# A diagonal recurrence whose first x block is fetched a stage earlier, with its short diagonals in another form and its last addition in three pieces

## The chip, the cores and the metric

The kernel runs on one core of a Trainium2 chip. The metric is the device time of one execution in microseconds; three executions of the kernel before stand beside one execution with the hardware profiler on. TensorE is called PE in the profile, VectorE DVE, ScalarE ACT, GpSimd POOL and SyncE SP; all of them, and the DMA queues that they issue to, run at once and meet only at semaphores.

## The reference, cut to what matters

Two layers work on `x` of shape (4, 128, 128, 128): image, row, column, channel. The first adds a convolution layer with a gated scan to `x`. The second normalises the result and runs a two-dimensional LSTM over it, whose output is added to `x` again:

```python
def col_step(carry, cols):          # one cell (i, j) of every image
    h_l, c_l = carry                # left neighbour; h_u, c_u is the upper one
    f0 = sigmoid(pf0 + h_u @ uf0)
    f1 = sigmoid(pf1 + h_l @ uf1)
    hsum = h_u + h_l
    it = sigmoid(pi + hsum @ ui)
    ot = sigmoid(po + hsum @ uo)
    cp = tanh(pc + hsum @ uc)
    c = f0 * c_u + f1 * c_l + it * cp
    h = ot * tanh(c)
...
x = x + L0(group_norm(x))
x = x + L1(group_norm(x))           # L1: the recurrence over all rows and columns
```

A cell needs its upper and its left neighbour, so the 255 anti-diagonals of the 128 x 128 grid must follow one another, while the cells of one diagonal, and the four images, are independent.

## The kernel before, in words

Three stages run one after the other, each in a block of its own whose engines all meet at its end. Stage 1 does the convolutions. Stage 2 (L520 to L844) forms the first layer's output image by image (b = 0 to 3) and gathers the statistics of the second norm, `ln`. Image b - 1 is written to `out` in 16 stores (L724), which ACT issues while image b is computed; the last image stays in SBUF in `x2_last` (called `skewed_last` in the profile). The end of stage 2 is a short chain for `ln` over PE, DVE and POOL, whose last instruction is L695 on POOL.

Stage 3 (L881 on) is the recurrence. Diagonal d has n = 128 - |127 - d| cells in an image. Where n is at most 10 (`MERGED`) a diagonal is one step k with all four images; else it is two steps of two images each, and one step's engines work while the other's wait. A step's chain is:

- PE (L1089, L1097): bias and x products of five gates into PSUM ahead of time, then the products of h of the diagonal before.
- ACT: sigmoid of f0, f1 and i together (L1173), tanh of the candidate (L1177, L1180), sigmoid of o (L1183); x to f16 for three steps ahead (L1159).
- DVE: `kept` (L1214), `kept_sum` (L1219), `new` (L1225), `cell` (L1232); then after ACT's tanh of the cell (L1191) the new h.

h is held as f32 in `h_rows` and as two f16 parts, high and low, in `h_split`. There are three forms of handing h on. In the direct form (L1242) the high part is written first, straight from the product, then `h_rows` (L1251), then the low part (L1263); PE multiplies each gate with both neighbours' parts, 24 matmuls, of which i is complete after the 20th. In the summed form `h_rows` is written first, the high part is rounded from it (L1254), then the low part (L1263), then DVE adds the neighbours' parts into `hsum` (L1278), and PE does 6 matmuls for f0 and f1 and 9 on `hsum` for i, c and o. In the whole form (n of 73 to 92) f32 is multiplied. `summed(k)` chooses by the size of the next diagonal: before, the summed form serves sizes of at most 10 and of over 72.

Diagonals are grouped in blocks of eight (`ROWS`), 32 in all, the last of seven (d = 248 to 254). For each block SP loads x from `out` and `x2_last` into one of three slots `xhat` (`load`, L1023, four DMAs: L1034, L1037), ACT normalises it in place with `ln` (L1154) at rows 1 to 4 of the block before, and after the block's last h POOL adds `h_rows` (one of two slots) to `out` in DRAM with an accumulating DMA (L1068). Row 0 of block blk waits for the addition of block blk - 2, since it reuses its slot. SP's order at the start is load(0), load(1), four stores of `x2_last` to `out` of 2 MB each (L1043), load(2) and so on; POOL's first addition waits for those stores (`x2_stored`). In the second half of the diagonals POOL also clears columns of `h_rows` (L1056).

At the start of stage 3 DVE clears both `cell`, both `h_split` and `hsum` (L1201) and sets `ones` (L1202), POOL clears both `h_rows` (L1073), and ACT loads its table (shown at L1161) and then waits for the x of block 0.

Of the kernel before, what the change touches and what calls it, by code (L numbers as in the profile page):

```python
# [26 lines left out]
F32 = mybir.dt.float32  # L27
# [492 lines left out]
def stage2(nc, keep, ln, conv, stats, x_res, w_out, b_out, group_mean, out, x2_last):  # L520

    with ExitStack() as ctx:
# [47 lines left out]
        by_scalar = sem("by_scalar")  # L570
        bias_ready = sem("bias_ready")
        folded = sem("folded")
        image_stats = sem("image_stats")
# [48 lines left out]
        def _(sp):  # L622
# [7 lines left out]
            for n in range(B * CHUNKS):  # L630
                b, chunk = divmod(n, CHUNKS)
                s = n % RING
                if n >= RING:
                    wait_until_used(sp, n - RING, 0)
                    wait_until_used(sp, n - RING, 1)
                sp.dma_start(h_in[s][:], conv[:, chunk * CHUNK:(chunk + 1) * CHUNK, b, :]).then_inc(h_loaded[s], 16)
                if b == IN_PLACE:
                    continue
                sp.dma_start(x_in[s][:], x_res[b, :, chunk * CHUNK * TILES:(chunk + 1) * CHUNK * TILES]
                             ).then_inc(x_loaded[s], 16)  # L640

        @block.tensor
# [56 lines left out]
        def _(act):  # L699
# [7 lines left out]
            for n in range(B * CHUNKS):  # L707
# [27 lines left out]
                act.wait_ge(folded, b + 1)  # L735
                if b == B - 1:
                    break
            for image, images in enumerate((2, 1)):
# [142 lines left out]
def stage3(nc, prepared, ln, x2_last, out):  # L881
# [10 lines left out]
    with ExitStack() as ctx:  # L892
# [6 lines left out]
        w_split, w_bias, bias, ps_scale = prepared["w_split"], prepared["w_bias"], prepared["bias"], prepared["ps_scale"]  # L899
        w_full = prepared["w_full"]  # L900
        ones = sb("ones", [P, 2 * HW], BF16)
# [16 lines left out]

        states_clear = sem("states_clear")
        x2_loaded = [sem(f"x2_loaded{s}") for s in range(X2_SLOTS)]  # L920
        x2_stored = sem("x2_stored")
# [29 lines left out]
        def x_row(k):  # L951

            d, b0, b1 = steps[k]
            i0, n = diagonal(d)
            return xhat[d // ROWS % X2_SLOTS][:, d % ROWS, b0:b1, i0:i0 + n]

# [5 lines left out]
        def summed(k):  # L962

            d = steps[k][0] + 1
            return d < DIAGS and not MERGED < diagonal(d)[1] <= DIRECT

# [55 lines left out]
        def _(sp):  # L1022
            def load(blk):  # L1023
                d0, rows = blocks[blk]
                c0, c1 = span(blk)
                s = blk % X2_SLOTS
                if blk >= X2_SLOTS:
                    sp.wait_ge(x_lo_ready, last_of_block(blk - X2_SLOTS) + 1)
# [9 lines left out]

            load(0)
            load(1)  # L1040
            for q in range(4):
                r0, r1 = q * HW // 4, (q + 1) * HW // 4
                sp.dma_start(out[:, B - 1, r0:r1, :].rearrange("c r i -> c (r i)"), x2_last[:, r0 * HW:r1 * HW]  # L1043
                             ).then_inc(x2_stored, 16)
            for blk in range(2, len(blocks)):
                load(blk)

        @block.gpsimd
        def _(pool):
# [7 lines left out]

            def add_rows(blk):
                d0, rows = blocks[blk]
                s = blk % H_SLOTS  # L1060
                r0 = d0 % HW
                pool.wait_ge(h_done, h_at(last_of_block(blk)))
                if blk == 0:
                    pool.wait_ge(x2_stored, 64)
                if blk >= HW // ROWS:
                    turned = blk - HW // ROWS
                    pool.wait_ge(h_added[turned % H_SLOTS], 16 * (turned // H_SLOTS + 1))
                pool.dma_start(out[:, :, r0:r0 + rows, :].rearrange("c b r i -> c b (r i)"),  # L1068
                               h_rows[s][:, :, 0:rows].rearrange("p b r i -> p b (r i)"), accum_op=ALU.add
                               ).then_inc(h_added[s], 16)  # L1070

            for s in range(H_SLOTS):
                pool.memset(h_padded[s][:], 0.0).then_inc(h_cleared, 1)  # L1073
            for blk in range(len(blocks)):
                if blk >= HW // ROWS:
                    clear_left(blk)
                add_rows(blk)
            for s in range(H_SLOTS):
                pool.wait_ge(h_added[s], 16 * sum(blk % H_SLOTS == s for blk in range(len(blocks))))

        @block.tensor
        def _(pe):
            pe.wait_ge(states_clear, 1)
            for k, (d, b0, b1) in enumerate(steps):
# [33 lines left out]
                prev = h_split[(d + 1) % 2]  # L1118
                if before[k] is not None:
                    pe.wait_ge(h_done, high_at(before[k]))  # L1120
# [25 lines left out]
        def _(act):  # L1146
            def normalise(blk, b):
# [3 lines left out]
                s = blk % X2_SLOTS  # L1151
                act.wait_ge(x2_loaded[s], 16 * B * (blk // X2_SLOTS + 1))
                x = xhat[s][:, 0:rows, b, c0:c1]
                act.activation(x, x, ACT.Identity, bias=ln[:, 0, b:b + 1], scale=ln[:, 1, b:b + 1]  # L1154
# [40 lines left out]
        def _(dve):  # L1195
# [3 lines left out]

            for t in (cell[0], cell[1], h_split[0], h_split[1], hsum):  # L1200
                dve.memset(t[:], 0.0)  # L1201
            dve.memset(ones[:], 1.0).then_inc(states_clear, 1)  # L1202
            for k in range(AHEAD):
# [62 lines left out]
            def h_sums(k):  # L1266
# [7 lines left out]
                elif summed(k):  # L1274
# [4 lines left out]
                                      split[:, :, b0:b1, 1 + j0:1 + j0 + m], ALU.add).then_inc(sums_done, 1)  # L1279

            kept_parts(0)
            for k, (d, _, _) in enumerate(steps):
# [26 lines left out]
def build(nc, out, x_tiles, toeplitz, x_res, skewed_x, corner_x, corner_kernels, w_out, b_out, group_mean, identity, lstm_w, lstm_b, lstm_b_row):  # L1309
# [3 lines left out]
    with ExitStack() as ctx:  # L1313
        ln = ctx.enter_context(nc.sbuf_tensor("ln", [P, 2, B], F32))
        kept = kept_buffers(nc, ctx)
        x2_last = ctx.enter_context(nc.sbuf_tensor("skewed_last", [P, S_LEN], F32))
        stage1(nc, kept, skewed_x, x2_last, x_tiles, toeplitz, corner_x, corner_kernels, identity, lstm_w, lstm_b, lstm_b_row, conv, stats)
        stage2(nc, kept, ln, conv.rearrange("q (h ph) (b t) -> (q h) ph b t", h=2, b=B), stats, x_res,
               w_out, b_out, group_mean, out, x2_last)
# [106 lines left out]
```

## Time and profile before

| what | us |
|---|---|
| three executions: median (lowest to highest) | 2035.3 (2034.33 to 2038.38) |
| the profiled execution, its own time | 2036.65 |
| its span, first to last instruction | 2034.8 |
| stage 3, from its first instruction to the end | 765.2 to 2034.8 |
| last h written | 2021.14 |

The busy shares of the page are means over the whole span; stage 3 holds 1270 of the 2035 us. What a change at its start or its end is worth is read from the order of instructions there. A time in a row is counted from the start of the span; a name in brackets behind an instruction says how long its engine had been idle and what ended that.

### The profile page before, as it was taken

What the parts mean: (1) busy time and instruction counts of PE and PEld (TensorE: products, weight loads), DVE (VectorE), ACT (ScalarE), POOL (GpSimd) and SP (SyncE); (2) the same over time, 40 slices, a digit from 0 to 9 for tenths busy, and PEclk for the clock granted to TensorE, in tenths of its full rate; (3) what the DMA queues carried; (4) which work ended last, traced back from release to release, by engine and by line L of the source; (5) the groups of instructions that cost most, each with busy time, mean ns of one, the idle gap of its engine ahead of it and who ended that gap; (6) DMA issues with size and microseconds to landing.
All of it is one profiled execution on the core that took longest, in us unless ns stands there. A gap on an engine that the chain in (4) does not pass through costs nothing.

```text
span 2034.8 us, 50237 instructions
## 1 busy us (share of the span) xinstructions
PE 1839.5 (90%) x20185; PEld 1405.1 (69%) x20185; DVE 1668.2 (82%) x4904; ACT 1303.6 (64%) x2931; POOL 295.5 (15%) x386
## 2 busy tenths in 40 slices
PE   6999999998678774899999999999999999999984
PEld 2444444443223324789999989988899899999873
DVE  4899988876687764788887899999999987888874
ACT  2777676766314424677777767666666677777763
POOL 3344343432111111000000000000000000000000
PEclk9999999999799985899999999999999999999995
DMA  7677878663889989665634333333322334335446
GB/s 303 260 284 275 314 285 307 258 250 130 286 321 385 384 307 234 115 121 96 115 74 76 79 81 84 84 81 79 73 49 59 67 76 86 68 59 106 70 84 114
DMA packets 220091, 334.73 MB, mean 164 GB/s; under 512 B 134352, under 2 KB 171600, under 8 KB 215248
## 3 DMA queue, kind: packets, MB, share of 16 engines
q1 hardware_dynamic: 196048, 239.49, 35.6%
q0 software_dynamic: 16896, 66.85, 17.9%
q10 hardware_dynamic: 6912, 25.17, 3.1%
q8 instruction: 158, 2.59, 0.5%
q14 instruction: 77, 0.63, 0.1%
HBM read 188.68 MB, written 133.96 MB: 159 GB/s over the span
## 4 chain that ended last, share of the span: by engine, by line
PE 27%; DVE 25%; ACT 5%; issue 3%; SPq 1%; POOL 0%; DMA 0%; DVEq 0%; ACTq 0%
PE gates_ps L1089 19%; DVE kept L1214 5%; ACT tanh_c L1191 4%; DVE cell L1232 4%; DVE h_rows L1251 3%; PE gates_ps L1114 3%; DVE h_split L1263 3%; DVE kept_sum L1219 3%; PE gates_ps L1097 3%; DVE new L1225 3%; PE gates_ps L1110 2%; DVE hsum L1278 2%; DVE h_split L1254 2%; SPq L1034 1%; DVE h_split L1242 1%
## 5 line engine op out<-in xcount | busy, mean ns | idle before, releaser
L1089 PE MATMUL gates_ps<-x_split,gate_w_split 128*128 128x26 f16 (+48 forms) x7350 | 525.0, 222 | 15.2 <-issue 12.1
L1089 PEld LDWEIGHTS gates_ps<-x_split,gate_w_split 128*128 128x128 f16 x7350 | 457.9, 98 | 21.6 <-issue 12.6
L274 PE MATMUL conv_ps<-x_in,toep 128*128 128x512 f32 x1024 | 459.7, 602 | 8.9 <-POOL x_in L253 8.3
L1089 PE MATMUL gates_ps<-h_split,gate_w_split 128*128 128x22 f16 (+44 forms) x6942 | 398.9, 208 | 44.0 <-DVE h_split L1254 23.3
L1089 PEld LDWEIGHTS gates_ps<-h_split,gate_w_split 128*128 128x128 f16 x6942 | 340.4, 98 | 61.5 <-DVE h_split L1254 25.1
L274 PEld LDWEIGHTS conv_ps<-x_in,toep 128*128 128x128 f32 x1024 | 190.2, 191 | 231.7 <-issue 219.3
L1191 ACT ACTIVATE tanh_c<-cell 128x36 f32<-128x36 f32 (+31 forms) x490 | 154.9, 316 | 286.5 <-DVE cell L1232 286.1
L1173 ACT ACTIVATE gates<-gates_ps,ps_scale 128x108 f32<-128x108 f32 (+31 forms) x490 | 287.1, 586 | 78.3 <-PE gates_ps L1089 50.4
L1214 DVE TENSOR_TENSOR kept<-gates,cell 128x72 f32<-128x72 f32 (+31 forms) x490 | 213.5, 436 | 67.0 <-ACT gates L1173 63.1
L310 ACT ACTIVATE gate<-conv_ps 64x1024 f32<-64x1024 f32 x128 | 130.4, 1019 | 169.7 <-PE conv_ps L274 168.5
L1068 POOL DMA_DIRECT2D out<-h_rows x32 | 38.9, 1215 | 1200.6 <-DVE h_rows L1251 898.2
L1097 PE MATMUL gates_ps<-ones,gate_w_bias 65*128 65x28 bf16 (+62 forms) x2100 | 201.7, 219 | 6.2 <-DVE ones L1202 5.3
L372 DVE TENSOR_TENSOR prod<-conv_ps,gate 64x1024 f32<-64x1024 f32 x128 | 156.1, 1220 | 57.5 <-ACT gate L310 54.4
L1251 DVE TENSOR_TENSOR h_rows<-gates,tanh_c 128x36 f32<-128x36 f32 (+31 forms) x490 | 145.1, 296 | 55.5 <-ACT tanh_c L1191 45.3
L1183 ACT ACTIVATE gates<-gates_ps,ps_scale 128x36 f32<-128x36 f32 (+31 forms) x490 | 182.3, 372 | 0.0
L1180 ACT ACTIVATE cand<-gates_ps,gate_bias,ps_scale 128x82 f32<-128x82 f32 (+29 forms) x350 | 169.7, 485 | 0.0
L253 POOL TENSOR_SCALAR x_in<-x_in,shift_scale 128x1152 f32<-128x1152 f32 x128 | 166.1, 1312 | 6.8 <-POOL shift_scale L248 6.8
L1089 PE MATMUL gates_ps<-hsum,gate_w_split 128*128 128x186 f16 (+42 forms) x1449 | 153.8, 250 | 7.2 <-DVE hsum L1278 1.9
L1232 DVE TENSOR_TENSOR cell<-kept_sum,new 128x36 f32<-128x36 f32 (+31 forms) x490 | 146.2, 298 | 16.9
L1159 ACT CAST x_split<-xhat 128x36 f16<-128x36 f32 (+31 forms) x490 | 151.0, 309 | 0.0
L1097 PEld LDWEIGHTS gates_ps<-ones,gate_w_bias 65*128 65x128 bf16 x2100 | 142.2, 98 | 11.3 <-DVE ones L1202 5.4
L1198 DVE TENSOR_TENSOR x_split<-xhat,x_split 128x36 f16<-128x36 f32 (+31 forms) x490 | 142.9, 292 | 3.1 <-ACT x_split L1159 3.1
(122 smaller groups left out, 2319.0 us busy)
## 6 DMA issues: line engine op xcount, KB each, us to landing
x_in<-x_tiles SPq DMA_DIRECT2D x32, 2312.0 KB, 8.8
out<-h_rows POOLq DMA_DIRECT2D x31, 2048.0 KB, 14.0
conv_scratch<-soft SPq DMA_DIRECT2D x32, 1024.0 KB, 5.2
h_in<-conv_scratch SPq DMA_DIRECT2D x64, 512.0 KB, 7.2
xr_in<-x_res SPq DMA_DIRECT2D x48, 512.0 KB, 8.9
toep<-toeplitz SPq DMA_DIRECT2D x32, 512.0 KB, 3.6
out<-skewed ACTq DMA_DIRECT2D x32, 512.0 KB, 7.2
out<-skewed_last ACTq DMA_DIRECT2D x16, 512.0 KB, 7.3
```

The source lines that it names most:

```text
L253: op = pool.tensor_scalar(xs, xs, shift_scale[s][:, 0, b:b + 1], shift_scale[s][:, 1, b:b + 1], ALU.add, ALU.mult)
L274: mm = pe.matmul(conv_ps[m % CONV_RING][:, bb * TILES:(bb + 2) * TILES], toep[g % TOEP_SLOTS][:, c, right, :], rhs, start=(right == 0), st ...
L372: dve.tensor_tensor(prod[g % 2][main, c // 2], conv_ps[m % CONV_RING][main], gate[c // 2][main], ALU.mult).then_inc(prod_done, 1)
L1089: return pe.matmul(gate_ps[g], w_split[:, w_half, part, GATES.index(g), :], rhs, start=start, stop=stop, skip_group_check=True)
L1097: pe.matmul(columns(ps[k % 2][:, PS_SLOT[g], :], k), w_bias[0:BIAS_ROWS, q * P:(q + 1) * P], columns(ones[0:BIAS_ROWS], k), start=(g != "f ...
L1173: act.activation(gates[s][:, 0:3, 0:cols], ps[s][:, 0:3, 0:cols], ACT.Sigmoid, scale=ps_scale[:, 0:1]).then_inc(act_done, 1)
L1180: act.activation(columns(cand[s], k), columns(ps[s][:, PS_SLOT["c"], :], k), ACT.Tanh, bias=bias[:, NSIG:NSIG + 1], scale=ps_scale[:, 0:1] ...
L1183: act.activation(columns(gates[s][:, 3], k), columns(ps[s][:, PS_SLOT["o"], :], k), ACT.Sigmoid, scale=ps_scale[:, 0:1]).then_inc(act_done, 1)
L1191: act.activation(packed(tanh_c[s], k), cell[d % 2][:, b0:b1, 1 + i0:1 + i0 + n], ACT.Tanh).then_inc(act_done, 1)
L1214: dve.tensor_tensor(packed(kept[k % 2], k), packed(gates[k % 2][:, 0:2], k), up_left, ALU.mult).then_inc(cell_done, 1)
L1232: dve.tensor_tensor(cell[d % 2][:, b0:b1, 1 + i0:1 + i0 + n], packed(kept_sum[k % 2], k), packed(new[k % 2], k), ALU.add).then_inc(cell_do ...
L1251: dve.tensor_tensor(h_here(k), o, t, ALU.mult).then_inc(h_done, H_STEP if whole(k) else 1)
```

## The change

1. The x of block 0 is a tile of its own, `x_first` (128 partitions x 8 x 4 x 8). In stage 2 SP waits for the 48 stores of images 0 to 2 and loads three images of it from `out`; ACT copies the fourth. Stage 3 has no load(0) any more. Since slot 0 of `xhat` is free, load(1), load(2) and load(3) are all issued ahead of the four stores of `x2_last`.
2. `summed(k)` is true only where the next diagonal has over 72 cells; for at most 10 the direct form takes the place of the summed one. That concerns d = 0 to 8 and d = 244 to 253, each with one chain to the next diagonal: 19.
3. The last block's addition is split in rows 0 to 3, 4 to 5 and 6, each issued when its own diagonals are done.
4. POOL clears `h_split` ahead of `h_rows`; DVE sets `ones` first, then clears `cell`; `hsum` is not cleared.

```diff
@@ stage 2, SP
+            for image, images in enumerate((2, 1)):
+                sp.wait_ge(stored[image], 16 * STORES * images)
+            for b in range(B - 1):
+                sp.dma_start(keep["x_first"][:, :, b], out[:, b, 0:T, 0:T]).then_inc(first_loaded, 16)
+            sp.wait_ge(first_loaded, 16 * (B - 1))
@@ stage 2, ACT, after the last fold
+                    act.copy(keep["x_first"][:, :, b],
+                             skewed[image][:, 0:T * HW].rearrange("p (r i) -> p r i", i=HW)[:, :, 0:T])
@@ stage 3
-            return d < DIAGS and not MERGED < diagonal(d)[1] <= DIRECT
+            return d < DIAGS and diagonal(d)[1] > DIRECT
...
-            load(0)
-            load(1)
+            for blk in range(1, X2_SLOTS + 1):
+                load(blk)
             for q in range(4):
...
-            for blk in range(2, len(blocks)):
+            for blk in range(X2_SLOTS + 1, len(blocks)):
                 load(blk)
@@ POOL
+            def pieces(blk):
+                rows = blocks[blk][1]
+                return [(0, rows)] if blk + 1 < len(blocks) else [(0, 4), (4, 6), (6, rows)]
...
-                pool.wait_ge(h_done, h_at(last_of_block(blk)))
+                pool.wait_ge(h_done, h_at(last_step_of[d0 + z - 1]))
...
+            for s in range(2):
+                pool.memset(h_split[s][:], 0.0).then_inc(split_cleared, 1)
             for s in range(H_SLOTS):
                 pool.memset(h_padded[s][:], 0.0).then_inc(h_cleared, 1)
...
-                add_rows(blk)
+                for a, z in pieces(blk):
+                    add_rows(blk, a, z)
@@ PE
-                if before[k] is not None:
+                if before[k] is None:
+                    pe.wait_ge(split_cleared, 2)
+                else:
                     pe.wait_ge(h_done, high_at(before[k]))
@@ ACT
+                if blk:
+                    act.wait_ge(x2_loaded[s], 16 * B * (blk // X2_SLOTS + (s > 0)))
+                    x = xhat[s][:, 0:rows, b, c0:c1]
+                else:
+                    x = x_first[:, :, b]
@@ DVE
-            for t in (cell[0], cell[1], h_split[0], h_split[1], hsum):
+            dve.memset(ones[:], 1.0).then_inc(states_clear, 1)
+            for t in cell:
                 dve.memset(t[:], 0.0)
-            dve.memset(ones[:], 1.0).then_inc(states_clear, 1)
```

## Rows read from the trace of the kernel before

**Rows 1.** The page: span, and the chain that ended last by engine.

```profile
span 2034.8 us, 50237 instructions
PE 27%; DVE 25%; ACT 5%; issue 3%; SPq 1%; POOL 0%; DMA 0%; DVEq 0%; ACTq 0%
```

**Rows 2.** Timeline where stage 3 begins: start, us, engine, instruction, idle before it.

```profile
765.20 1.65 SPq L1034 DMA_DIRECT2D xhat<-out  x3
765.20 6.97 POOL L1073 MEMSET h_rows<- 128x4097 f32 x2 [0.49 <-POOLq L522]
765.20 1.28 ACT L1161 ACT_TABLE_LOAD   x1 [5.15 <-PEq L522]
...
769.74 1.43 ACT L1154 ACTIVATE xhat<-xhat,ln 128x64 f32<-128x64 f32 x4 [3.26 <-DMA xhat<-skewed_last]
...
774.04 0.17 DVE L1251 TENSOR_TENSOR h_rows<-gates,tanh_c 128x4 f32<-128x4 f32 x1 [0.19 <-ACT tanh_c L1191]
```

**Rows 3.** Windows: us, busy (instructions) by engine, PE clock, DMA share, GB/s.

```profile
752.00:764.70 12.70, 5.62 (x10) 2.37 (x10) 6.57 (x11) 2.82 (x9) 1.92 (x5) 0.72 0.01 5
...
2005.00:2007.00 2.00, 0.85 (x20) 0.71 (x21) 1.21 (x8) 0.31 (x3) 0.37 (x1) 0.50 0.96 96
2007.00:2016.40 9.40, 4.72 (x126) 3.96 (x122) 5.36 (x33) 3.68 (x19) 0.00 (x0) 0.50 1.03 204
...
2025.50:2033.50 8.00, 0.00 (x0) 0.00 (x0) 0.00 (x0) 0.00 (x0) 0.00 (x0) 0.50 1.03 202
```

**Rows 4.** Timeline: the summed form, from d = 8 and from d = 249.

```profile
795.07 0.20 DVE L1251 TENSOR_TENSOR h_rows<-gates,tanh_c 128x36 f32<-128x36 f32 x1 [0.20 <-ACT tanh_c L1191]
796.39 0.36 ACT L1173 ACTIVATE gates<-gates_ps,ps_scale 128x120 f32<-128x120 f32 x1 [1.36 <-PE gates_ps L1089]
...
2008.34 0.19 DVE L1251 TENSOR_TENSOR h_rows<-gates,tanh_c 128x24 f32<-128x24 f32 x1 [0.20 <-ACT tanh_c L1191]
2008.80 0.46 PE L1089 MATMUL gates_ps<-h_split,gate_w_split 128*128 128x20 f16 x6 [1.25 <-DVE h_split L1254]
...
2009.62 0.31 ACT L1173 ACTIVATE gates<-gates_ps,ps_scale 128x60 f32<-128x60 f32 x1 [1.31 <-PE gates_ps L1089]
```

**Rows 5.** Timeline: the direct form at d = 9, PE idle before it; and with 42 columns.

```profile
799.71 0.21 DVE L1242 TENSOR_TENSOR h_split<-gates,tanh_c 128x40 f16<-128x40 f32 x1 [2.01 <-ACT tanh_c L1191]
799.97 0.82 PE L1089 MATMUL gates_ps<-h_split,gate_w_split 128*128 128x22 f16 x24 [2.95 <-DVE h_split L1242]
800.78 0.32 ACT L1173 ACTIVATE gates<-gates_ps,ps_scale 128x66 f32<-128x66 f32 x1 [1.10 <-PE gates_ps L1089]
...
834.15 1.01 PE L1089 MATMUL gates_ps<-h_split,gate_w_split 128*128 128x42 f16 x24
835.12 0.37 ACT L1173 ACTIVATE gates<-gates_ps,ps_scale 128x126 f32<-128x126 f32 x1
```

**Rows 6.** Timeline: the load of block 2, the first addition, d = 16.

```profile
774.31 20.62 SPq L1034 DMA_DIRECT2D xhat<-out  x3
795.92 1.45 POOL L1068 DMA_DIRECT2D out<-h_rows  x1 [23.76 <-DVE h_split L1263]
799.00 0.55 ACT L1154 ACTIVATE xhat<-xhat,ln 128x192 f32<-128x192 f32 x1 [1.78 <-DMA xhat<-skewed_last]
822.56 0.19 DVE L1251 TENSOR_TENSOR h_rows<-gates,tanh_c 128x34 f32<-128x34 f32 x1
```

**Rows 7.** Timeline of the last blocks: additions of blocks 30 and 31, last h.

```profile
2003.46 1.21 POOL L1068 DMA_DIRECT2D out<-h_rows  x1 [21.86 <-DVE h_split L1254]
2020.97 0.17 DVE L1251 TENSOR_TENSOR h_rows<-gates,tanh_c 128x4 f32<-128x4 f32 x1 [0.27 <-ACT tanh_c L1191]
2021.84 1.23 POOL L1068 DMA_DIRECT2D out<-h_rows  x1 [16.47 <-DVE h_rows L1251]
```

**Rows 8.** DMA issues: KB each, median us from issue to landing.

```profile
out<-h_rows POOLq DMA_DIRECT2D x31, 2048.0 KB, 14.0
```

**Rows 9.** Waits over the span: us in total, times, longest.

```profile
PE gates_ps L1089 <- issue: 20.4, 14, 2.8
```

More of the change, by code:

```diff
@@ L571, in stage2 @@
         bias_ready = sem("bias_ready")
+        first_loaded = sem("first_loaded")
         folded = sem("folded")
@@ L899, in stage3 @@
         w_split, w_bias, bias, ps_scale = prepared["w_split"], prepared["w_bias"], prepared["bias"], prepared["ps_scale"]
-        w_full = prepared["w_full"]
+        w_full, x_first = prepared["w_full"], prepared["x_first"]
         ones = sb("ones", [P, 2 * HW], BF16)
@@ L919, in stage3 @@
         states_clear = sem("states_clear")
+        split_cleared = sem("split_cleared")
         x2_loaded = [sem(f"x2_loaded{s}") for s in range(X2_SLOTS)]
@@ L954, in x_row @@
             i0, n = diagonal(d)
+            if d < ROWS:
+                return x_first[:, d, b0:b1, i0:i0 + n]
             return xhat[d // ROWS % X2_SLOTS][:, d % ROWS, b0:b1, i0:i0 + n]
@@ L1026, in load @@
                 s = blk % X2_SLOTS
-                if blk >= X2_SLOTS:
+                if blk > X2_SLOTS:
                     sp.wait_ge(x_lo_ready, last_of_block(blk - X2_SLOTS) + 1)
@@ L1056, in clear_left, with add_rows @@
                 pool.memset(h_rows[s][:, :, :, i0:i1], 0.0).then_inc(h_cleared, 1)
-            def add_rows(blk):
-                d0, rows = blocks[blk]
+            def pieces(blk):
+                rows = blocks[blk][1]
+                return [(0, rows)] if blk + 1 < len(blocks) else [(0, 4), (4, 6), (6, rows)]
+            def add_rows(blk, a, z):
+                d0 = blocks[blk][0]
                 s = blk % H_SLOTS
                 r0 = d0 % HW
-                pool.wait_ge(h_done, h_at(last_of_block(blk)))
+                pool.wait_ge(h_done, h_at(last_step_of[d0 + z - 1]))
                 if blk == 0:
@@ L1067, in add_rows @@
                     pool.wait_ge(h_added[turned % H_SLOTS], 16 * (turned // H_SLOTS + 1))
-                pool.dma_start(out[:, :, r0:r0 + rows, :].rearrange("c b r i -> c b (r i)"),
-                               h_rows[s][:, :, 0:rows].rearrange("p b r i -> p b (r i)"), accum_op=ALU.add
+                pool.dma_start(out[:, :, r0 + a:r0 + z, :].rearrange("c b r i -> c b (r i)"),
+                               h_rows[s][:, :, a:z].rearrange("p b r i -> p b (r i)"), accum_op=ALU.add
                                ).then_inc(h_added[s], 16)
+            for s in range(2):
+                pool.memset(h_split[s][:], 0.0).then_inc(split_cleared, 1)
             for s in range(H_SLOTS):
@@ L1076, in _ @@
                     clear_left(blk)
-                add_rows(blk)
+                for a, z in pieces(blk):
+                    add_rows(blk, a, z)
             for s in range(H_SLOTS):
-                pool.wait_ge(h_added[s], 16 * sum(blk % H_SLOTS == s for blk in range(len(blocks))))
+                pool.wait_ge(h_added[s], 16 * sum(len(pieces(blk)) for blk in range(s, len(blocks), H_SLOTS)))
         @block.tensor
@@ L1151, in normalise @@
                 s = blk % X2_SLOTS
-                act.wait_ge(x2_loaded[s], 16 * B * (blk // X2_SLOTS + 1))
-                x = xhat[s][:, 0:rows, b, c0:c1]
+                if blk:
[3 more added lines that the diff above has]
+                    x = x_first[:, :, b]
                 act.activation(x, x, ACT.Identity, bias=ln[:, 0, b:b + 1], scale=ln[:, 1, b:b + 1]
@@ L1279, in h_sums @@
                                       split[:, :, b0:b1, 1 + j0:1 + j0 + m], ALU.add).then_inc(sums_done, 1)
+            dve.wait_ge(split_cleared, 2)
             kept_parts(0)
@@ L1317, in build @@
         stage1(nc, kept, skewed_x, x2_last, x_tiles, toeplitz, corner_x, corner_kernels, identity, lstm_w, lstm_b, lstm_b_row, conv, stats)
+        kept["x_first"] = ctx.enter_context(nc.sbuf_tensor("x_first", [P, T, B, T], F32))
         stage2(nc, kept, ln, conv.rearrange("q (h ph) (b t) -> (q h) ph b t", h=2, b=B), stats, x_res,
```

## The prediction

> **What bounds the kernel now.** I read the page first, then the timeline where stage 3 begins and ends, then windows for what the DMA moves there. No engine alone is the bound: the chain that ended last runs 27% on PE, 25% on DVE and 5% on ACT, that is from engine to engine, one diagonal after another [rows 1]. The change touches that chain in three places only. At its start, ACT has its table at 765.20 + 1.28 = 766.48 and then stands 3.26 us for the x of block 0 [rows 2]. In 19 short diagonals, each one single step, nothing overlaps and every instruction between one h and the next sigmoid counts [rows 4]. At its end, the last h is written at 2021.14, and the remaining 13.7 us of the span are POOL's issue at 2021.84 and a transfer that moves data until 2033.5, with every engine idle [rows 3, 7]. The long diagonals between are untouched.
>
> **Start (a).** The wait of 3.26 us [rows 2] goes: x_first is complete before stage 2 ends. What hides its fetch: in the last 12.7 us of stage 2 the DMA share is 0.01 [rows 3], so the stores for which SP waits are through and the queues empty; the same three loads plus the fourth took from 765.20 to 769.74, 4.5 us, in stage 3 [rows 2]. They end some 8 us ahead of the stage's end; without that cover they would cost up to 4.5. Nothing is queued on SP behind its wait in stage 2. ACT's additional copy of 64 elements lies beside the chain for ln, where ACT is busy 2.82 of 12.7 us. What is late next: ACT normalises from 766.48 on, and the chain from there to the first h (769.74 to 774.04, 4.30 us) stays, so h of d = 0 comes at 770.8. POOL's clearing must be through by then: 3.5 us for each `h_rows` [rows 2], whose rate, 4097 elements in 3.5, makes 0.45 for each `h_split` of 520 words (with its issue I take 1.0 for both). So the first `h_rows` is clear at 769.7, 1.1 us early, and it would cost if POOL needed 2.1 for the two. DVE saves three memsets that were already under ACT's wait: nothing. **Saved: 3.2** (2.0 to 3.3).
>
> **Short diagonals (b).** Summed form, from the start of h to the sigmoid of the next step: 1.32 from d = 8 (795.07 to 796.39) and 1.28 from d = 249 [rows 4]. In it lie two DVE instructions ahead of the low part and one behind it, then the first 3 of 9 matmuls. Direct form: the high part starts where h started; PE starts 0.26 later, and the sigmoid 0.81 after PE with 22 columns, 0.97 with 42 [rows 5]. That sums to 1.07 and 1.23. PE has 9 more matmuls (24 for 15), 20 of them ahead of the sigmoid, and they are in those 0.81; the low part is ready before the 17th, as in rows 5. So a link saves 1.32 - 1.23 = 0.1 near ten cells and 1.28 - 1.07 = 0.2 near six; below that the columns fall to 4 and it is 0.2 to 0.3. I take 0.2 for the nine links of the head: **1.8** (1.0 to 2.4), and for the three from d = 244 to 247, which are of seven to eleven cells: **0.4** (0.3 to 0.6). The seven after them do not count, see (d).
>
> **Block 2's load (c).** SP's load(2) is issued behind four stores of 2 MB; its three DMAs hold SP 20.62 us from 774.31 on, and ACT, in order, stands 1.78 us for it at 799.00 with the tanh of d = 9 behind it [rows 6]. After, load(2) and load(3) go ahead of the stores; the wait goes and I see no other on ACT. **Saved: 1.8** (0 to 2.0, the lower end if the wait only turns into one of the next paragraph's).
>
> **Last addition (d).** Block 30 is issued at 2003.46 and done moving at 2016.4, 12.94 us for eight rows; block 31 at 2021.84 and 2033.5, 11.66 for seven [rows 3, 7]. The difference gives 1.28 us a row and 12.94 - 8 x 1.28 = 2.7 fixed, of which 1.2 is POOL's issue, and part shows as the first 2 us at 96 GB/s against 204 after [rows 3]. Rows 0 to 3 are ready with d = 251, three diagonals ahead of the last h, that is while block 30 still moves: its end at 2016.4 is 4.7 before the last h. So the queue is fed without a gap, compute no longer sets the end, and what remains is block 30's end plus seven rows. Without any cost for a piece: 2016.4 + 7 x 1.28 = 2025.4. With all of the 2.7 for each of three, one behind the other: 2033.5, as now. I take a cost near the lower end, 0.8 in sum, since issue and first bytes of a piece lie under the piece before: 2026.2, **saved: 7.3** (0 to 8.1). Compute would be there in time: the last h at 2021.14 less 7 x 0.2, the issue (0.7 until it starts, 1.2 long), its row 1.3, makes 2022.9 even without what is saved earlier. Its slack of 3.3 is also why the seven last links are not counted.
>
> The Trainium skill, in DMA: Bandwidth & Descriptors, section Anatomy of one DMA, SWDGE (gpsimd) path, has a fixed cost of about 2.0 us for each DMA, mostly the confirmation that the last byte has landed, and speaks against splitting. By that figure two more DMAs would cost an estimated 4.0 and the sum would be 3.2 smaller than mine; the trace's own fixed part, 2.7, agrees with its size but doesn't show how much of it overlaps.
>
> **Sum.** 3.2 + 1.8 + 1.8 + 0.4 = 7.2 ahead of block 30's issue, and 7.3 at the end: 14.5 us. The profiled execution took 2036.65, of which the span is 2034.8; this makes 2022.1 for a profiled one. The median of the three runs is 1.35 lower, so I forecast 2035.3 - 14.5 = **2020.8**. A difference of 0.2%, 4.1 us, is about what a measurement of this kernel can tell from none.
>
> **Rivals.**
>
> *Block 0's addition becomes a wait.* SP issues one load more ahead of the stores, 2 to 3 us by [rows 2], so POOL's first addition, now at 795.92, moves to some 798.5 and lands 14.0 later [rows 6, 8], at 812.5. Diagonal 16 needs its slot; its h, now at 822.56, would come at 822.56 - 6.8 = 815.8. The margin is 3.3 us, less than two diagonals. If the stores are slower by more than that, the head gives back 1 to 4 us: some 2023.5. For it: margin small. Against: no such wait now. Chance 0.17.
>
> *The pieces run one after the other.* All 2.7 us for each: the end saves nothing, 7.2 is left: 2028.1. For it: the trace has no two additions in flight at once. Against: POOL waits for nothing between them. Chance 0.13.
>
> *Slower: a piece costs by its packets.* Each addition has a packet for each of 512 partition and image pairs, whatever its rows. If a packet took as long with 512 B as with 4 KB, every piece would need the 11.4 us (2005.0 to 2016.4) of block 30: the end is 2016.4 + 34.2 + 1.3 - 7.2 = 2044.7 on the span's scale, 9.9 slower: 2045.2. It decides from 8.1 us a piece on. Against: seven rows take a whole row's share, 1.28, less than eight. Chance 0.04.
>
> *PE's stalls move.* PE stood 14 times, 20.4 us in sum, at most 2.8, for nothing that the profile shows [rows 9]. The 171 more matmuls shift where they fall; one or two more or longer ones cost 3 to 6, and as many fewer give it: 2025 or 2017. Chance 0.12 for such a loss. The Trainium skill, in Runtime: NRT & Kernel Launch, section Instruction fetch mechanics, says that an engine's instructions are fetched in blocks of 256 and the crossing is mostly hidden. If those stalls are such crossings, they are not hidden here: 2.8 us.
>
> **Chances and range.** The forecast (2017 to 2024.5) 0.54; addition of block 0 0.17; pieces in series 0.13; stalls 0.12; packets 0.04. From 2016 to 2029 leaves out the packets, part of the stalls, and sums with two rivals at once: 2 in 10. Faster than 2031.2 in all but the packets and rare doubles: 0.93; within 0.2% 0.03; slower 0.04.
>
> **What would show it.** Start: ACT's first L1154 right behind its table load, no idle; h of d = 0 near 770.8. Short diagonals: L1254 gone at them, PE x24, and 1.0 to 1.2 from h to sigmoid. Block 2: no idle for a DMA ahead of L1154. End: four additions without a gap in the DMA windows after block 30's issue, and from the last h to the span's end near 8 us instead of 13.7. I am wrong if the queue pauses between pieces, if the GB/s fall well under 204 in the last piece, or if DVE's h of d = 0 or of d = 16 waits for POOL or a DMA.

## Result, and the profile after

The changed kernel takes 2028.64 us in the median (2026.24 to 2030.7, 8 runs), the kernel before 2036.84 (2032.42 to 2040.72, 8 runs); the ratio is 0.9961, 95% interval 0.9948 to 0.9973. That is 8.2 us faster where 14.5 were forecast, and above the 2017 to 2024.5 that the forecast allowed for itself. The profiled execution spans 2026.9 us, against 2034.8 before.

Where does the difference lie? I measure each event from the first instruction of stage 3, 765.20 before and 763.84 after. (That start differs by some us between executions of one and the same kernel: it is at 767.36 in a second trace of the changed kernel, E5 below. So its 1.36 us are none of the change's.)

| event, us after stage 3's start | before | after | difference |
|---|---|---|---|
| h of d = 0 | 8.84 | 5.66 | -3.2 |
| h of d = 9 | 34.51 | 27.97 | -6.5 |
| h of d = 16 | 57.36 | 53.39 | -4.0 |
| addition of block 2 issued | 82.44 | 80.20 | -2.2 |
| of block 26 | 1134.68 | 1131.65 | -3.0 |
| of block 30 | 1238.26 | 1238.75 | +0.5 |
| from there to the end of the span | 31.34 | 24.31 | -7.0 |

The start, the short diagonals of the head and the load of block 2 gave 6.5 us of the 6.8 worked out. All of it was gone again when block 30 was issued: some 4 us between d = 9 and block 2, and 3.5 between blocks 26 and 30. (Half of that 3.5 is this one trace: from block 26 to block 30 it takes 107.1 us here, 105.2 in E5, and 103.6 before.) Only the 7.0 of the last addition reached the end.

The timeline of the changed kernel at the start answers to [rows 2]: ACT goes on right behind its table, and POOL's clearing is through at 772.62, needed by no one then.

```profile
763.84 1.28 ACT L1186 ACT_TABLE_LOAD   x1 [4.86 <-PEq L522]
...
765.14 1.43 ACT L1179 ACTIVATE x_first<-x_first,ln 128x64 f32<-128x64 f32 x4
...
769.50 0.18 DVE L1267 TENSOR_TENSOR h_split<-gates,tanh_c 128x4 f16<-128x4 f32 x1 [0.19 <-ACT tanh_c L1216]
769.58 0.16 DVE L1276 TENSOR_TENSOR h_rows<-gates,tanh_c 128x4 f32<-128x4 f32 x1
```

For h of d = 0 DVE waited for nothing but tanh, although the first `h_rows` was clear only at 769.16 (765.65 and half of 6.97), 0.4 us earlier; the memsets of `h_split` took 1.87 us, not the 1.0 that I had taken from the element count.

A short link answers to [rows 4] (d = 3 to 4; timeline of the changed kernel):

```profile
776.66 0.19 DVE L1267 TENSOR_TENSOR h_split<-gates,tanh_c 128x16 f16<-128x16 f32 x1 [0.19 <-ACT tanh_c L1216]
...
776.91 0.81 PE L1109 MATMUL gates_ps<-h_split,gate_w_split 128*128 128x20 f16 x24 [1.01 <-DVE h_split L1267]
...
777.71 0.31 ACT L1198 ACTIVATE gates<-gates_ps,ps_scale 128x60 f32<-128x60 f32 x1 [1.08 <-PE gates_ps L1109]
```

1.05 us from h to sigmoid where the sum had 1.07. From d = 0 to d = 8 the eight links took 19.6 us (769.50 to 789.10) for 21.0.

Then the loads, the stores and the first additions (changed kernel, SP and POOL; it answers to [rows 6]):

```profile
766.35 4.92 SPq L1046 DMA_DIRECT2D xhat<-out  x3
771.31 0.81 SPq L1049 DMA_DIRECT2D xhat<-skewed_last  x1
772.16 3.57 SPq L1046 DMA_DIRECT2D xhat<-out  x3
775.77 1.14 SPq L1049 DMA_DIRECT2D xhat<-skewed_last  x1
776.96 4.02 SPq L1055 DMA_DIRECT2D out<-skewed_last  x4
```
```profile
801.76 1.45 POOL L1085 DMA_DIRECT2D out<-h_rows  x1 [29.15 <-DVE h_rows L1276]
814.08 1.23 POOL L1085 DMA_DIRECT2D out<-h_rows  x1 [10.87 <-DVE h_split L1288]
```
```profile
817.23 0.19 DVE L1276 TENSOR_TENSOR h_rows<-gates,tanh_c 128x34 f32<-128x34 f32 x1 [2.26 <-DMA out<-h_rows]
```

The stores begin 13.1 us after the start of stage 3, not 5.6 (770.77 before), since the loads of blocks 2 and 3 took SP 5.7 and 4.7 us. The first addition is 7.2 us later, the second 6.3 us earlier, so that they follow one another with hardly a gap, and d = 16 waits 2.26 us for the first.

PE's waits for nothing shown, over the span (it answers to [rows 9]), and near the end from the timeline of PE:

```profile
PE gates_ps L1109 <- issue: 25.6, 16, 2.7
```
```profile
1963.65 0.39 PE L1109 MATMUL gates_ps<-h_split,gate_w_split 128*128 128x40 f16 x7 [2.15 <-issue]
1985.90 0.24 PE L1109 MATMUL gates_ps<-x_split,gate_w_split 128*128 128x24 f16 x3 [1.78 <-issue]
1991.84 0.34 PE L1109 MATMUL gates_ps<-x_split,gate_w_split 128*128 128x22 f16 x7 [2.31 <-issue]
```

They were 20.4 in 14 before. In what follows I call such a wait a stall, and sum the ones on the gate matmuls and the bias matmuls of stage 3: head (before 1000 us) 14.8 before and 17.1 after, end (after 1700 us) 6.5 and 10.6. Whoever counts PE's instructions between two of them finds a rule. Windows from stall to stall, of the changed kernel, columns as in [rows 3], PE's matmuls first and its weight loads second:

```profile
796.49:801.04 4.55, 3.63 (x129) 3.55 (x128) 2.75 (x23) 3.43 (x17) 0.00 (x0) 0.50 0.50 205
801.04:810.96 9.92, 7.26 (x256) 7.00 (x256) 6.59 (x50) 5.68 (x30) 1.45 (x1) 0.67 0.77 133
810.96:817.43 6.47, 3.78 (x128) 3.69 (x128) 2.30 (x17) 2.70 (x14) 1.23 (x1) 0.50 1.15 202
817.43:823.63 6.20, 4.08 (x129) 3.99 (x128) 4.47 (x32) 4.02 (x18) 0.00 (x0) 0.50 1.10 207
```

It is always 128 of each or a multiple, in the traces of both kernels: a stall can fall only each 256 instructions. Of the 17 in the changed kernel 15 fall while an addition moves, and the two at 796.49 and 801.04 while the stores of `x2_last` do. The stall that ends at 817.43 is 2.69 us long and so covers nearly all of DVE's wait of 2.26 us that ends at 817.23.

The trace also shows what PE stands for. The page has a DMA queue named instruction; first the kernel before, then the changed one (packets, MB, share):

```profile
q8 instruction: 158, 2.59, 0.5%
```
```profile
q8 instruction: 159, 2.61, 0.5%
```

That is one packet of 16384 bytes for each 256 of PE's matmuls and weight loads (2 x 20185 before, 2 x 20356 after). In the trace of the changed kernel each of the 17 stalled matmuls starts 2.2 to 2.5 us after the start of such a packet. The packet itself starts 0.8 us in the median (0.4 to 1.4) after the first matmul of the 256 before, where nothing else moves, and 3.7 us (3.1 to 4.3) after it while an addition moves (both in the first and last diagonals). So PE stands for its next 256 instructions, and beside an addition 256 of them take 6.2 to 6.5 us (four times in a row from 804.77 to 830.10), however short the chain is: what the chain saves there, the stall gets.

The end (changed kernel, POOL from the timeline, then windows; they answer to [rows 7] and the last of [rows 3]):

```profile
2002.59 1.21 POOL L1085 DMA_DIRECT2D out<-h_rows  x1 [23.72 <-DVE h_split L1288]
...
2012.64 1.23 POOL L1085 DMA_DIRECT2D out<-h_rows  x1 [8.15 <-DVE h_split L1288]
2016.82 1.22 POOL L1085 DMA_DIRECT2D out<-h_rows  x1 [2.96 <-DVE h_split L1288]
2018.99 1.21 POOL L1085 DMA_DIRECT2D out<-h_rows  x1 [0.95 <-DVE h_rows L1276]
```
```profile
2006.10:2015.30 9.20, 5.08 (x172) 4.82 (x173) 4.41 (x30) 3.41 (x19) 1.23 (x1) 0.50 1.07 211
2015.30:2025.60 10.30, 1.07 (x35) 0.90 (x31) 1.76 (x12) 1.32 (x8) 2.42 (x2) 0.50 1.12 177
```

The queue never empties. The pieces move 7 rows in some 10 us, 177 GB/s for 211 of the full block, and the span ends 8.2 us after the last h (2018.70) instead of 13.7.

### The profile page after: what moved, and what is told of

Its sections match the earlier page's. It is cut to its first block, busy times and chain, and to the rows that moved or that the text cites. A ratio compares the mean times of both kernels' runs of the same rounds, so it can differ in the third digit from the quotient of the medians.

```text
span 2026.9 us, 50563 instructions
## 1 busy us (share of the span) xinstructions
PE 1840.7 (91%) x20356; PEld 1412.4 (70%) x20356; DVE 1660.2 (82%) x4881; ACT 1303.3 (64%) x2932; POOL 298.9 (15%) x390
## 4 chain that ended last, share of the span: by engine, by line
PE 28%; DVE 25%; ACT 6%; issue 3%; POOL 0%; DVEq 0%; ACTq 0%
PE gates_ps L1109 20%; DVE kept L1239 5%; ACT tanh_c L1216 4%; DVE cell L1257 4%; DVE h_rows L1276 3%; PE gates_ps L1134 3%; DVE h_split L1288 3%; DVE kept_sum L1244 3%; PE gates_ps L1117 3%; DVE new L1250 3%; PE gates_ps L1130 2%; DVE hsum L1303 2%; DVE h_split L1279 2%; DVE h_split L1267 1%; ACT gates L1198 1%
## 5 line engine op out<-in xcount | busy, mean ns | idle before, releaser
L1109 PE MATMUL gates_ps<-x_split,gate_w_split 128*128 128x26 f16 (+48 forms) x7350 | 527.2, 223 | 17.4 <-issue 14.8
L1109 PE MATMUL gates_ps<-h_split,gate_w_split 128*128 128x20 f16 (+45 forms) x7284 | 408.0, 207 | 40.7 <-DVE h_split L1267 19.5
L1109 PEld LDWEIGHTS gates_ps<-h_split,gate_w_split 128*128 128x128 f16 x7284 | 350.7, 99 | 56.0 <-DVE h_split L1267 31.5
L1109 PE MATMUL gates_ps<-hsum,gate_w_split 128*128 128x186 f16 (+35 forms) x1278 | 145.8, 259 | 7.0 <-DVE hsum L1303 2.1
L1184 ACT CAST x_split<-xhat 128x36 f16<-128x36 f32 (+30 forms) x482 | 149.6, 310 | 0.0
L1250 DVE TENSOR_TENSOR new<-gates,cand 128x36 f32<-128x36 f32 (+31 forms) x490 | 142.2, 290 | 3.0 <-ACT cand L1202 3.0
```

Source lines behind the costliest of these rows:

```text
L1109: return pe.matmul(gate_ps[g], w_split[:, w_half, part, GATES.index(g), :], rhs, start=start, stop=stop, skip_group_check=True)
L1250: dve.tensor_tensor(columns(new[k % 2], k), columns(gates[k % 2][:, 2], k), columns(cand[k % 2], k), ALU.mult).then_inc(cell_done, 1)
```

## Experiments

All ratios are against the kernel before, run on the same chip in turn, with a 95% interval. Times after the start of stage 3 and stalls are from one trace each.

**E1, the short diagonals alone** (on the kernel before).

```diff
-            return d < DIAGS and not MERGED < diagonal(d)[1] <= DIRECT
+            return d < DIAGS and diagonal(d)[1] > DIRECT
```

> The kernel before with the direct form for short diagonals alone. My forecast's theory (a link saves 0.2 us, the end is set by the last h, so all 19 links count): 3.5 to 4.5 us faster, PE's stalls in sum as before (20 us). Rival, that the 171 more matmuls move PE's stalls: the head gains 1.6 us, but in the last forty diagonals PE's waits for nothing shown grow from 6.5 to about 10 us, so the sum is between 2 us faster and the same.

Measured: 2037.28, ratio 1.0009 (1.0000 to 1.0018). No gain. Block 30 is issued 2.9 us later after stage 3's start (1241.18 for 1238.26), the end from there is 1.7 shorter (29.66). The head's eight links save what they should, 1.5 us, and ACT then waits 2.85 us longer for block 2 at d = 9 (its timeline; 1.78 before):

```profile
802.58 0.55 ACT L1154 ACTIVATE xhat<-xhat,ln 128x192 f32<-128x192 f32 x1 [4.63 <-DMA xhat<-skewed_last]
```

The stalls of the end are 9.2 us, and seven of the nine stand before the same matmuls as the seven of the changed kernel. So the forms alone buy nothing: the head's part is swallowed by a transfer, and the end's is paid back in stalls.

**E2, the three pieces alone** (on the kernel before): the POOL part of the diff that defines `pieces` and `add_rows(blk, a, z)`, without the clearing.

> The kernel before with the last addition in three pieces alone. Theory: the queue is fed without a gap, 7.0 us faster (5.5 to 8), all of it after block 30's issue, and PE's stalls as before, since PE's instructions are the same. If part of the 7 us of the changed kernel came from elsewhere, or if pieces cost a fixed time each, 2 to 5.

Measured: 2029.98, ratio 0.9968 (0.9956 to 0.9980), 6.5 us faster. From block 30's issue to the end it is 24.61 us, block 30 itself at 1238.73 as before. This part is 6.5 of the 8.2 us; the three others together, 7.2 us by the sum, are left with some 1.7, and the intervals of the two ratios overlap.

**E3, all but the short diagonals** (on the changed kernel): the line of E1 the other way round.

> The changed kernel with the summed form for short diagonals again. PE's instruction order is that of the kernel before but for one wait. Theory of the moved stalls: stalls at the end of the run return to 6.5 us and the kernel is level with the changed one or up to 2 us faster, though it lacks the short links' gain; diagonal 16 still waits about 2 us for the addition of block 0. Rival, the stalls have nothing to do with PE's instruction positions: 3 to 4 us slower than the changed kernel.

Measured: 2028.16, ratio 0.9962 (0.9950 to 0.9975), level with the changed kernel. Stalls at the end 6.45 us, five of the six before the same matmuls as in the kernel before; the head's stay at 17.5. The wait that I expected at d = 16 did not come. The h of d = 16 comes 4.7 us earlier than before (52.66), and yet block 2 is issued 0.7 us later (83.12): stalls between them took it all. So the form is neutral in sum, and the head's larger stalls don't come from it. Which other part brings them is not shown; E6, with another order of the loads, has 16.5.

**E4, 49 more matmuls on PE** (on the changed kernel), where PE waits for x anyway.

```diff
             pe.wait_ge(states_clear, 1)
+            for _ in range(49):
+                pe.matmul(ps[0][:, 0, 0:4], w_bias[0:BIAS_ROWS, 0:P], ones[0:BIAS_ROWS, 0:4],
+                          start=True, stop=True, skip_group_check=True)
```

> The changed kernel with 49 additional tiny matmuls on PE (98 instructions with their weight loads) at the start of stage 3, where PE waits for x anyway; their result is overwritten. With the 162 instructions that the nine links of the head add they make 260, close to 256. Theory, that stalls come at fixed distances of 256 instructions and that their position against the additions decides: the stalls near the end come back to the places and the size of the kernel before (6.5 us for 10.6) and the kernel is 2 to 4 us faster than the changed one. Rival, position has nothing to do with it: same time as the changed kernel, within 1 us.

Measured: 2027.45, ratio 0.9961 (0.9949 to 0.9974): by time not to be told from the changed kernel. In the trace the end's stalls are 5.9 us for 10.6 and block 30 is issued 3.6 us earlier (1235.18), and the stalls stand where those of the kernel before do, two matmuls off. First the kernel before, then E4 (timeline of PE):

```profile
1963.83 0.41 PE L1089 MATMUL gates_ps<-h_split,gate_w_split 128*128 128x40 f16 x10 [1.75 <-issue]
1968.94 0.60 PE L1089 MATMUL gates_ps<-h_split,gate_w_split 128*128 128x38 f16 x14 [1.05 <-issue]
1990.69 0.42 PE L1089 MATMUL gates_ps<-x_split,gate_w_split 128*128 128x22 f16 x10 [1.55 <-issue]
```
```profile
1961.62 0.46 PE L1112 MATMUL gates_ps<-h_split,gate_w_split 128*128 128x40 f16 x12 [1.87 <-issue]
1966.47 0.55 PE L1112 MATMUL gates_ps<-h_split,gate_w_split 128*128 128x38 f16 x16 [0.79 <-issue]
1988.17 0.47 PE L1112 MATMUL gates_ps<-x_split,gate_w_split 128*128 128x22 f16 x12 [1.59 <-issue]
```

Position decides which matmul stalls; that is shown. That the 3.6 us count in the median is not: the ratio to the kernel before is the changed kernel's, 0.9961, where I had expected 2 to 4 us. In the trace itself 2.5 of the 3.6 are left at the end (1260.5 us from stage 3's start for 1263.0).

**E5, the changed kernel again**, for a second trace.

> The changed kernel once more, for a second trace. If PE's stalls come from its instruction positions, the seven near the end stand at the same places after stage 3's beginning as in the first trace, within 2 us, with 8 to 12 us in sum; if they are chance, other places, and a sum anywhere from 5 to 12.

Measured: one time, 2031.8. The places repeat to the matmul, the lengths do not: 8.9 us at the end for 10.6, with one stall of 0.65 missing and one of 0.36 new. DVE's wait at d = 16 is 0.95 us for 2.26, and from stage 3's start to the end it takes 1262.7 us for 1263.0.

```profile
1988.87 0.23 PE L1109 MATMUL gates_ps<-x_split,gate_w_split 128*128 128x24 f16 x3 [2.11 <-issue]
1994.53 0.34 PE L1109 MATMUL gates_ps<-x_split,gate_w_split 128*128 128x22 f16 x7 [2.04 <-issue]
```

**E6, one load fewer ahead of the stores** (on the changed kernel).

```diff
-            for blk in range(1, X2_SLOTS + 1):
+            for blk in range(1, X2_SLOTS):
                 load(blk)
...
-            for blk in range(X2_SLOTS + 1, len(blocks)):
+            for blk in range(X2_SLOTS, len(blocks)):
```

> The changed kernel with load(1) and load(2) ahead of the four stores and load(3) behind them. Theory: in the changed kernel the third load puts the stores, and so the addition of block 0, 3 to 4 us later than the two loads of before did; the addition then starts at 34 us into stage 3 instead of 37.9, diagonal 16 does not wait for it, block 2's addition is issued 2 to 3 us earlier relative to the start, and the kernel is 1 to 3 us faster than the changed one. Rival, the delay is hidden and only PE's stalls cost: the same within 1 us.

Measured: 2027.34, ratio 0.9960 (0.9947 to 0.9972). The mechanism came as expected: block 0's addition at 33.71 instead of 37.92, and no wait of DVE for it. But block 2 is issued at 80.31, as in the changed kernel (80.20): in the place of the wait stand stalls (16.5 us in the head, 12 for 10 of them). The 2.26 us were not a loss of their own, and the rival was right.

**E7, the stores at the end of stage 2** (on the changed kernel).

```diff
@@ stage 2, ACT
                 if b == B - 1:
+                    for q in range(4):
+                        r0, r1 = q * HW // 4, (q + 1) * HW // 4
+                        act.dma_start(out[:, b, r0:r1, :].rearrange("c r i -> c (r i)"),
+                                      x2_last[:, r0 * HW:r1 * HW]).then_inc(keep["x2_stored"], 16)
```

> The changed kernel with the four stores of the last image issued by ACT at the end of stage 2, where the queues are empty, instead of by SP behind three loads. Theory: the addition of block 0 is then set by its own h (about 23 us into stage 3) and not by the stores; it is over before diagonal 16, and no two additions follow without a gap, so the head loses neither the wait of 2.3 nor more than 15 us in stalls: 3 to 5 us faster than the changed kernel. Rival: block 1's x, needed with diagonal 1, now comes late behind 8 MB of stores and ACT waits 5 to 10 us for it: slower by 2 to 6.

Measured: 2037.83, ratio 1.0012 (1.0003 to 1.0021), 10 us slower than the changed kernel by the two ratios. The rival was right, with more than it asked: block 1's x comes behind the 8 MB.

```profile
787.74 0.49 ACT L1179 ACTIVATE xhat<-xhat,ln 128x128 f32<-128x128 f32 x1 [14.90 <-DMA xhat<-skewed_last]
```

The head's stalls fall to 10.6 us. In this run the second addition is issued 9.4 us after the first has landed, and in E6, with 16.5 us of stalls, 4.4 us after; whether that distance is the reason was not tried.

**E8, few columns** (on the changed kernel, blocks 0 to 3 and 28 to 30; block 31 keeps its pieces). The expectation names blocks 27 to 30; the kernel as run took those within four of the end, of which 31 is excepted. Waits for `h_added` count four DMAs for such a block.

```diff
+                if few_columns(blk):
+                    c0, c1 = span(blk)
+                    for b in range(B):
+                        pool.dma_start(out[:, b, r0 + a:r0 + z, c0:c1], h_rows[s][:, b, a:z, c0:c1], accum_op=ALU.add
+                                       ).then_inc(h_added[s], 16)
+                    return
```

> The changed kernel where the additions of blocks 0 to 3 and 27 to 30 carry only the columns that those diagonals have (8 to 40 of 128), with one DMA for each image. The additions' bytes fall to 6 to 30%, their packets grow from 512 to 4096 in each addition. Theory that PE's stalls come while an addition moves: they shrink with the time that it takes; if packets of 32 to 160 B are cheap (less than 30 ns each and engine) the additions take 4 to 8 us for 11 and the stalls of head and end fall from 17 and 10.6 to under 18 in sum, 5 to 10 us faster. If each small packet costs as much as the load of x shows at most (4.5 us for 4096) it is at the better end; if an accumulating packet has a high fixed price of 100 ns or more, 25 us for an addition, slower by 5 to 15.

Measured: 2027.47, ratio 0.9964 (0.9950 to 0.9978): level with the changed kernel, not 5 to 10 us faster. The head answers strongly: its stalls are 6.8 us for 17.1, and block 26 is issued 11.5 us earlier (1120.20). The end loses all of it: from block 26 to 30 it takes 112.5 us for 107.1, and from there 29.4 for 24.3. Timeline of its DVE:

```profile
1944.87 0.21 DVE L1293 TENSOR_TENSOR h_rows<-gates,tanh_c 128x46 f32<-128x46 f32 x1 [6.15 <-POOL h_rows L1079]
1973.71 0.19 DVE L1293 TENSOR_TENSOR h_rows<-gates,tanh_c 128x30 f32<-128x30 f32 x1 [6.28 <-POOL h_rows L1079]
```

POOL clears the next block's slot behind its four issues, 6.3 us. In the head such an addition moves for 6.9 to 8.0 us where a full one takes about 12, and beside it the instruction packet of PE starts 2.1 us after the block before began (median), not 3.7. That is why the stalls are short.

**E9, the clearing ahead** (on the changed kernel).

```diff
-                if blk >= HW // ROWS:
-                    clear_left(blk)
+                if HW // ROWS <= blk + 1 < len(blocks):
+                    pool.wait_ge(h_done, h_at(last_step_of[blocks[blk][0]]))
+                    clear_left(blk + 1)
                 for a, z in pieces(blk):
```

> The changed kernel where POOL clears the next block's slot ahead of waiting for this block's last h, instead of behind this block's addition. Theory: DVE's eight waits for that clearing at row 0 of blocks 24 to 31 (5.7 us in sum in both traces) go, and the rest is as in the changed kernel: 3 to 6 us faster. Rival: the waits lie beside PE's stalls and the other half-step, 0 to 2 us.

Measured: 2028.38, ratio 0.9964 (0.9951 to 0.9976). All eight waits of DVE for POOL's clearing are gone from the trace, and the time is the changed kernel's: the rival was right. Stalls at the end are 12.8 us, the most of all runs.

**E10, few columns in blocks 0 to 4**, with E6 and E9 (`few_columns` is `blk < 5`).

> As the last, and one load fewer ahead of the stores, and the additions of blocks 0 to 4 carry only the columns that exist. Theory: the head's part of the few-columns run (block 26 comes 11.5 us earlier after stage 3's start, its stalls 6.8 for 17 us) without its price at the end (DVE waits of 6 us for POOL's clearing, three times): 13 to 18 us faster than the changed kernel, some 2012.

Measured: 2017.48, ratio 0.9909 (0.9894 to 0.9923). By the two ratios that is 10.6 us faster than the changed kernel, less than the 13 expected at least. The head's part came as expected (stalls 6.2 us, block 26 issued at 1119.73, 11.9 us earlier); the stalls of the end are 12.7 us. E6 and E9 alone gained nothing, so the gain is that of the few columns, or of the three together.

TensorE's granted clock is a rival cause: it is 1.0 (2.4 GHz) from 53.2 us after stage 3's start on, in the changed kernel mostly 0.5 (1.2 GHz) until 69.7. But d = 17 to d = 18 takes 2.67 us at the one and 2.72 at the other. And the lead over the changed kernel grows where that one stalls: 4.1 us at d = 16, 7.7 at d = 20 and still at d = 26, 10.9 at d = 30, 12.3 from d = 36 to the second half. So the clock is at most a small part of it.

**E11, few columns at both ends** (blocks 0 to 4 and 27 to 30), with E6 and E9.

> As the last, and few columns also in the additions of blocks 27 to 30, with the clearing ahead of them. Theory: the stalls of the end fall from 9 to some 3 us and the last pieces find an empty queue, so that the last h sets the end: 4 to 9 us faster than the last kernel. Rival: POOL's 6.3 us for four issues, or the slot of blocks 28 to 31 that comes free later, make a new wait in each of four blocks: the same or slower.

Measured: 2015.54, ratio 0.9899 (0.9885 to 0.9913): 20.7 us faster than before and, by the two ratios, 12.6 faster than the changed kernel; 1.9 us and overlapping intervals separate it from E10, where 4 to 9 were expected. Its stalls are 5.2 us in the head and 6.2 at the end. PE's waits over the span, in sum, for 25.6 in the changed kernel:

```profile
PE gates_ps L1127 <- issue: 10.8, 15, 2.5
```

Of the 15 five, of 0.2 to 1.1 us, do not stand at a 256th instruction, so the fetch stalls of this line went from 16 to 10, and most are shorter. The additions of the head move for 6.7 to 7.7 us, and beside few columns the instruction packet starts 1.9 us (median) after the block before began. Why it comes sooner beside many small packets than beside few large ones is open.

## Why the prediction was wrong, step by step

Ahead of block 30's issue the sum had 7.2 us, and none of it arrived: that issue is 0.5 us later after stage 3's start in one trace and 0.3 earlier in the other (E5). Behind it, 7.0 of 7.3 came. The step that failed is to add the savings of the head to that of the end, as if a shorter chain were a shorter run. The sum put PE's stalls at no change at all.

(a) The start: right where it is made. 3.18 us for 3.2, by the mechanism. The inner term was off: clearing `h_split` took POOL 1.87 us for 1.0, and the margin of the first `h_rows` was 0.4 us instead of 1.1.

(b) Short diagonals: the links were right, 1.05 us for 1.07 at five cells, 0.18 saved per link for 0.2. What failed is the step after it, to carry 1.8 and 0.4 us to the end of the run. E1 shows the form alone at 1.0009: it adds 9 matmuls and 9 weight loads to a step, so 162 instructions by the middle of the run, which moves every later place where PE can stall by 162 of 256; at the end the stalls grew from 6.5 to 10.6 and 8.9 us in two traces. Over all runs: the four with the old places (before, E2, E3, E4) have 5.9 to 6.5 us there, the seven with the new places and full additions at the end 8.4 to 12.8. I had that as a rival with 0.12 and a price of 3 to 6 us; the end's stalls grew by 4.1 us in the one trace of the changed kernel and by 2.4 in the other. I had treated the places as chance where the counts of PE's instructions between the stalls of [rows 9] would have given them.

(c) Block 2's load: right in place and size, 1.8 us, no wait for a DMA at d = 9. But with (a) and (b) it brought the head to where the first additions move.

(d) The last addition: right, 7.0 us for 7.3 in the trace, 6.5 by E2 alone. One reading was off: block 30's last packet ends at 2017.7 in the trace of the kernel before, not at 2016.4. The fixed 2.7 us of an addition were nearly all hidden behind the one before, as assumed. The Trainium skill's about 2.0 us for each DMA (DMA: Bandwidth & Descriptors, Anatomy of one DMA, SWDGE (gpsimd) path) did not add up here: pieces issued into a busy queue cost about 1.3 us more in sum (10.3 for 9.0 at full rate).

The sum failed in the head too, at a term that I mis-sized: the later start of the stores. I took one more load for 2 to 3 us and block 0's addition 2.6 us later after stage 3's start (798.5); the stores start 7.5 and the addition 7.2 us later. It lands 15.4 us after its issue and so reaches d = 16, for which I had a margin of 3.3; I had taken the median landing of 14.0, where block 0's own took 15.6 in the kernel before. So the rival that I gave 0.17 came, with 2.3 us of wait. E6 took that wait away and gained nothing measurable, so what the head really runs against is PE's fetch beside the additions, 6.2 to 6.5 us for 256 instructions: block 2's issue stayed at 80.3. E10 shows it from the other side: with small additions the same PE instructions come 11.9 us earlier to block 26.

From d = 9 on the gain of 6.5 us thus went in two lots, both into stalls and waits beside transfers: 4 us around the additions of blocks 0 and 1, whether they touch (the changed kernel) or not (E6), and 3.5 us, or 1.6 in E5, from block 26 to 30.

One number fits by luck: the rival *The pieces run one after the other* had 2028.1, and 2028.64 was measured. Its mechanism is the opposite of what happened. It kept the 7.2 us ahead of block 30 and gave up the end; the run kept the end and gave up the 7.2.

The rule from Runtime: NRT & Kernel Launch, Instruction fetch mechanics, in the Trainium skill, that instructions are fetched in blocks of 256, fits the count exactly: 128 matmuls and 128 weight loads between stalls, and 159 packets of queue q8. Its "mostly hidden" does not hold beside an addition: up to 3.5 us here (E5).

What stays open: why E4's 3.6 us, clear in the trace, do not show in its ratio (the lengths of stalls vary from run to run, E5, and one trace is one draw of them), and why an instruction packet starts some 3 us later beside a full addition.

## What to carry to other kernels

Before adding a gain at the start of a long run to one at its end, ask what stands between them that is set by transfers and not by the chain: here a load behind stores, an addition behind the stores, and stalls beside additions took back 6.5 us of true savings. Where an engine waits for its own instructions, a shorter chain only makes that wait longer; compare the times of the instruction queue's packets with the waits for nothing shown. A saving bought with more instructions on such an engine moves all its later stalls; count instructions between the stalls of the trace ahead of calling them chance. Where the last work is one large transfer, cut it so that only the last piece waits for the last result: 6.5 to 7 us for a few lines, with nothing in between that could take it back.

## What the runs showed of the hardware

- PE's stalls beside accumulating DMAs stand exactly 128 matmuls plus 128 weight loads apart, or a multiple, and all but one repeat at the same matmul in another execution (E5); their lengths, 0.2 to 3.5 us, do not. Only E8 and E11 have a few others, of up to 1.1 us.
- A packet of 16384 bytes on queue q8 comes for each 256 of PE's instructions. The stalled matmul starts 2.2 to 2.5 us after the packet's start; the packet starts 0.8 us after the block before began in quiet stretches, 3.7 us beside a full addition (changed kernel) and 1.9 to 2.1 us beside one of few columns (E8, E10, E11).
- An accumulating DMA of 1 MB or less queued behind another of the same kind starts without a gap: 211 GB/s for the full block, 177 for the pieces of 4, 2 and 1 rows.
- An addition of 8 to 40 columns in rows of 32 to 160 bytes, four DMAs with 4096 rows in sum, moves for some 7 us instead of 12 (17 to 88 GB/s), and PE's stalls of the head fall from 17 to 5 to 7 us (E8, E10, E11), although it takes POOL 6.3 us to issue for 1.2.
- SP's issue of a block's four loads took 2.4 to 3.0 us for the first one or two blocks and 4.7 to 5.7 for the blocks behind them in the changed kernel; why was not tried.
